# Attention row maxima: Relu of score differences for part of the second half, and 512-column dummy products behind each early row score

## The chip, the cores and the metric

One Trainium2 chip, 8 cores, one launch. The time is device microseconds of the slowest core. The batch has two sequences; four cores work on each, and every one of the four does the layers below for the whole sequence by itself (only the last layer is shared out), so no core waits for another. Each core has TensorE (PE; PEld are its weight loads), VectorE (DVE), ScalarE (ACT), GpSimd (POOL) and SyncE (SP, which issues most DMAs).

## The reference, cut to what matters

Four layers follow each other. The second and the third are multi-head attention with 16 heads of 16 columns over 1024 tokens of width 256, each with an MLP; the change lies in the attention that these two share.

```python
qkv = (h @ Wqkv + bqkv).reshape(B, L, 3, H, HD)
q, k, v = jnp.moveaxis(qkv, 2, 0)
scale = HD ** (-0.5)
attn = jnp.einsum('blhd,bmhd->bhlm', q, k) * scale
attn = jax.nn.softmax(attn, axis=-1)
out = jnp.einsum('bhlm,bmhd->blhd', attn, v).reshape(B, L, D)
```

The kernel subtracts each row's largest score before the exponential, as softmax does, so that maximum has to be found first.

## The kernel before, in words

`attention` (from line 2497) runs twice. Heads are taken four at a time (HG), queries in halves of 512 (HALF): that makes NH = 8 pieces h, each of four heads and one half of the queries, two to a group of heads. A piece has eight steps, one for each 128 keys; so there are 64 steps. Queries and keys lie in stacks of bf16 rows: an even head in partitions 0 to 47, an odd one in 64 to 111.

**Two passes.** The row pass finds the maxima. Its tile is a unit: 128 queries of a head against 512 keys, a product of 512 columns on PE (`row_scores`, L2680) into one of three PSUM banks (the ring 0, 1, 7), then a `tensor_reduce` on DVE (L2796). A row of 1024 keys takes two units, a piece 32. The key pass has the scores the other way round (`key_scores`, L2710), where the maximum comes in as a 49th row (the shift row) of the query stack; ACT takes the exponential of two heads at a time (L2848), and PE multiplies by the values (`values`, L2726).

**How piece 0 differs.** Nothing can be hidden behind a key pass yet, so ACT helps. For a pair of row groups (an even and an odd head) PE forms the product with the first 512 keys minus that with the last 512 (`spread`, L2695: keys, then the negated keys `minus_k`, added up in PSUM). ACT writes the Relu of it, 1024 columns, to `above` (L2878). One unit for the last 512 keys then suffices: DVE adds it to `above` and takes the maximum in a single operation (L2793, called a fold here), because max(a, b) = b + Relu(a - b). There are eight pairs (FIRST_PAIRS) and 16 folds.

**The order** is written out by hand, for every engine alike. `early` (the fills of step -1) is 16 units of piece 0, 14 of piece 1 (AHEAD_UNITS), and behind the second of these the turn of piece 0: DVE negates the 16 maxima (`negate`, L2807), PE transposes them (L2663), ACT copies them (L2863), and two DMAs, one of SP and one of ACT, write the shift rows (L2594). Those must have landed (`row_in`) before step 0. FIRST_FILLS mixes pairs and tiles on PE. Each tile waits until the one three places before it in the ring was read. From step 0 on, a step issues the two key scores, the values of the step before and four more units (STEP_UNITS), in STEP_ORDER. So units run ahead of the key pass until all 240 are done, in step 52.

**Dummies.** PE also computes products that nobody reads: ten transposes at the start, then `warm_halves` (L2744): one product of 512 columns in the even rows and one in the odd rows. One such two stands behind each tile once all pairs are issued, three more ahead of the turn.

## Time and profile before

| what | us |
|---|---|
| two runs | 926.18 and 931.53, median 928.85 |
| the profiled execution | 929.87, of which the span of its slowest core (7) is 928.3 |
| spans of cores 0 to 7 | 915.1, 924.5, 923.5, 920.4, 922.4, 921.8, 922.6, 928.3 |
| busy on core 7 | PE 677.0, DVE 656.9, ACT 537.6, POOL 257.0 |

The profile shows one execution, and its page the slowest core; other views can be asked for any core. A row of the timeline is a run of like instructions on one engine: when it starts, how long it lasts, and in brackets how long the engine was idle before it and for whom. PEclk is the granted share of TensorE's full clock.

### The profile page before, as it was taken

The page shows a single profiled execution, that of the slowest core. Times are in us where ns is not written, and L with a number is a line of the kernel's source. Part 1 is how long each engine was busy: PE and PEld are TensorE (multiplying, and loading weights), DVE is VectorE, ACT ScalarE, POOL GpSimd, SP SyncE. Part 2 cuts the span into 40 slices and gives each one's busy share as a digit, 9 for nine tenths or more (in the row PEclk, how much of TensorE's full clock was granted, in tenths as well). Part 3 has the DMA queues.
Part 4 walks back from the last instruction along what each step waited for, and adds up shares of the span by engine and source line. Part 5 has one row for each costly group of instructions (what it writes and reads, how often), then busy time and mean ns, then how long its engine had stood idle before and what let it go on. Part 6 is the DMA issues. An engine that isn't in the chain of part 4 may idle for free. (4 is left out here: it accounts for less than half of the span.)

```text
span 928.3 us, 16572 instructions; the slowest of 8 cores (915.1 to 928.3 us)
## 1 busy us (share of the span) xinstructions
PE 677.0 (73%) x5148; PEld 334.8 (36%) x5148; DVE 656.9 (71%) x1373; ACT 537.6 (58%) x674; POOL 257.0 (28%) x246
## 2 busy tenths in 40 slices
PE   1234574144768999999974887799999998466876
PEld 0112233122534333333342476433333334244464
DVE  3676756877775999999417468579999952787622
ACT  4867863136934488777852624437777786263422
POOL 1121326445644004000002833400540000354433
PEclk9657787557978999999987997779999999787997
DMA  8994000021034101000004003410100000211000
GB/s 262 336 320 157 8 1 1 0 73 75 1 103 110 36 2 36 2 2 1 2 2 109 39 1 112 111 36 1 37 2 2 2 2 2 66 82 41 1 1 12
DMA packets 18468, 50.77 MB, mean 55 GB/s; under 512 B 3904, under 2 KB 10957, under 8 KB 15950
## 3 DMA queue, kind: packets, MB, share of 16 engines
q1 hardware_dynamic: 18376, 49.70, 17.5%
q8 instruction: 45, 0.74, 0.3%
q14 instruction: 39, 0.32, 0.1%
q10 hardware_dynamic: 8, 0.00, 0.0%
HBM read 45.16 MB, written 4.47 MB: 53 GB/s over the span
## 5 line engine op out<-in xcount | busy, mean ns | idle before, releaser
L2848 ACT ACTIVATE arena<-ps 128x1024 f32<-128x1024 f32 x256 | 247.6, 1022 | 77.9 <-PE ps L2710 77.6
L2796 DVE TENSOR_REDUCE arena<-ps 128x1 f32<-128x512 f32 x448 | 275.8, 683 | 15.5 <-PE ps L2680 13.7
L2726 PE MATMUL ps<-arena 128*32 128x256 f32 x2048 | 159.9, 392 | 3.4 <-ACT arena L2848 1.4
L2680 PE MATMUL ps<-arena 48*128 48x512 bf16 x480 | 155.9, 397 | 2.8 <-DVE arena L2793 1.4
L2710 PE MATMUL ps<-arena 49*128 49x512 bf16 x512 | 115.7, 384 | 4.6 <-ACT arena L2848 4.1
L2680 PEld LDWEIGHTS ps<-arena 48*128 48x128 bf16 x480 | 41.4, 94 | 129.2 <-issue 126.1
L2010 POOL TENSOR_TENSOR arena<-arena,neghalf 128x4 f32<-128x4 f32 (+1 forms) x12 | 16.9, 1406 | 243.9 <-DVE arena L1973 110.3
L2144 PE MATMUL ps<-arena,w 128*128 128x512 bf16 (+1 forms) x244 | 61.8, 419 | 17.1 <-DVE arena L2136 15.5
L2726 PEld LDWEIGHTS ps<-arena 128*32 128x32 f32 x2048 | 43.5, 108 | 71.3 <-issue 66.0
L2642 POOL COPY arena<-arena 128x64 f32<-128x64 f32 x64 | 11.6, 236 | 165.6 <-PE ps L2726 165.3
L1399 PE MATMUL ps<-ident,arena 128*128 128x128 f32 x108 | 20.2, 346 | 46.5 <-DVE arena L1295 18.1
L1787 PE MATMUL ps<-ident,arena 128*128 128x128 f32 x160 | 24.4, 302 | 36.0 <-PEq L1230 9.7
L2144 PE MATMUL ps<-w,arena 128*128 128x256 bf16 x380 | 44.9, 279 | 5.2 <-DVE arena L2283 1.5
L2144 PEld LDWEIGHTS ps<-arena,w 128*128 128x128 bf16 x244 | 27.0, 113 | 48.7 <-issue 32.9
L2144 PEld LDWEIGHTS ps<-w,arena 128*128 128x128 bf16 x380 | 37.7, 100 | 11.9 <-issue 6.6
L1813 PE MATMUL ps<-w,arena 128*128 128x512 bf16 x96 | 29.3, 452 | 15.4 <-DVE arena L1633 10.0
L2710 PEld LDWEIGHTS ps<-arena 49*128 49x128 bf16 x512 | 29.9, 93 | 27.6 <-issue 22.2
L2814 DVE RECIPROCAL arena<-ps 128x16 f32<-128x16 f32 x16 | 4.0, 251 | 49.6 <-PE ps L2735 49.6
L157 PE MATMUL ps<-ident 128*128 128x128 f32 x270 | 33.4, 280 | 5.9 <-PEq L2197 4.7
L1787 PEld LDWEIGHTS ps<-ident,arena 128*128 128x128 f32 x160 | 19.9, 156 | 43.9 <-issue 43.7
L2130 ACT ACT_TABLE_LOAD x6 | 7.7, 1283 | 46.2 <-PE ps L1399 43.3
L1399 PEld LDWEIGHTS ps<-ident,arena 128*128 128x128 f32 x108 | 16.4, 180 | 49.7 <-issue 49.1
(396 smaller groups left out, 1221.7 us busy)
## 6 DMA issues: line engine op xcount, KB each, us to landing
arena<-in_ada_w SPq DMA_DIRECT2D x6, 1536.0 KB, 21.5
arena<-in_w SPq DMA_DIRECT2D x7, 1024.0 KB, 11.9
arena<-qk SPq DMA_DIRECT2D x72, 64.0 KB, 2.2
qk<-arena SPq DMA_DIRECT2D x16, 256.0 KB, 2.5
arena<-in_cond_w SPq DMA_DIRECT2D x1, 3584.0 KB, 13.9
arena<-in_w SPq DMA_DIRECT2D x3, 768.0 KB, 8.1
arena<-in_w SPq DMA_DIRECT2D x1, 2048.0 KB, 25.4
arena<-in_ada_w SPq DMA_DIRECT2D x1, 1792.0 KB, 10.0
```

What stands on the lines that cost most here:

```text
L157: nc.tensor.transpose(m.ps[:, bank * BANK:bank * BANK + P], m.ident[:, :], m.ident[:, :])
L1399: mm = nc.tensor.transpose(m.ps[:, bank + t * P:bank + (t + 1) * P], src[:, t, k * P:(k + 1) * P], m.ident[:, :])
L1787: mm = nc.tensor.transpose(m.ps[:, bank + t * P:bank + (t + 1) * P], src[:, t, :], m.ident[:, :])
L1813: mm = nc.tensor.matmul(m.ps[:, base + j * BANK:base + (j + 1) * BANK], ints[:, c % 2, k, t * P:(t + 1) * P], w_up[:, k, cols], start=(k = ...
L2010: pool.tensor_tensor(rstd[:, c % 2, 0:n], ve[:, c % 2, 0:n], m.neghalf[:, 0:n], ALU.pow).then_inc(rstd_ready.sem, 1)
L2144: mm = nc.tensor.matmul(out, lhs, rhs, start=(j == 0), stop=(j == n - 1))
L2642: ins = pool.tensor_copy(v_st[:, i % 2, t, :, 0:HD], v[:, b * TB + t, hg * HG * HD:(hg + 1) * HG * HD].rearrange("p (j d) -> p j d", j=HG))
L2680: return nc.tensor.matmul(m.ps[:, bank:bank + BANK], q_st[rows, s, j // 2, q * P:(q + 1) * P], k_st[rows, s, j // 2, half * BANK:(half + 1 ...
L2710: mm = nc.tensor.matmul(m.ps[:, bank:bank + BANK], k_st[rows, s, r, t * P:(t + 1) * P], q_st[rows, s, r, q * HALF:(q + 1) * HALF], start=T ...
L2726: mm = nc.tensor.matmul(m.ps[32 * j:32 * j + 32, PV_BANK + cols.start:PV_BANK + cols.stop], v_st[:, h // 2 % 2, t, j, :], prob[:, step % S ...
L2796: nc.vector.tensor_reduce(maxes[:, h % 2, col, half:half + 1], m.ps[:, bank:bank + BANK], AX.X, ALU.max).then_inc(maxed.sem, 1)
L2848: nc.scalar.activation(prob[:, step % SLOTS, 2 * r:2 * r + 2, :].rearrange("p j n -> p (j n)"), m.ps[:, (2 + 2 * r) * BANK:(4 + 2 * r) * B ...
```

## The change

Piece 1's first four pairs are done as piece 0 does all of its own: difference on PE, Relu on ACT, fold on DVE. So there are 12 early pairs (EARLY_PAIRS) and 24 early units, all of them folds, in place of 16 folds and 14 plain ones; a stage has 232 units and not 240. From step 0 on, four units to a step as before. `above` keeps eight places: a Relu of piece 1 waits until the fold eight pairs before it is done. `maxes` is filled with a low value at the start, as folded rows write only one of the two halves.

On ACT the order is Relu 0 to 9, the copy and the DMA of piece 0's turn, Relu 10 and 11, then the exponentials. On PE the dummies change: `warm_rows` is one product of 512 columns in the even rows (partitions 0 to 47), into the bank of the values; one stands behind every early tile (25 of them), and eight more (WARM_LAST) ahead of step 0. The dummies in both row halves go. The turns of pieces 1 to 6 are due one unit earlier (TURN_BEHIND). The bias addition on POOL is written in another place of the loop but stays in the same place of POOL's order; key scores get their banks from a list that holds pairs too, and come out in the same banks.

```diff
-STEP_UNITS = UNITS // TB
 STEP_ORDER = (("keys", 0), "tile", ("keys", 1), ("values", 0), "tile", "tile", ("values", 1), "tile")
...
 
 
 FIRST_UNITS = HG * TQ
-FIRST_PAIRS = FIRST_UNITS // 2
+ROW_PAIRS = FIRST_UNITS // 2
+AHEAD_PAIRS = 4
+EARLY_PAIRS = ROW_PAIRS + AHEAD_PAIRS
+STEP_UNITS = 4
 LOWEST = -3.0e38
 
-WARM_ROWS, WARM_FIRST, WARM_UNIT, WARM_TURN, WARM_END = 20, 10, 1, 3, 10
-AHEAD_UNITS = 14
-TURN_BEHIND = 4
-
-FIRST_FILLS = ("pair",) * 2 + ("unit",) + ("unit", "unit", "pair") * (FIRST_PAIRS - 2) + ("unit",) * 3
+WARM_ROWS, WARM_FIRST, WARM_UNIT, WARM_LAST, WARM_END = 20, 10, 1, 8, 10
+TURN_BEHIND = 3
+
+FIRST_FILLS = ("pair",) * 2 + ("tile",) + ("tile", "tile", "pair") * (EARLY_PAIRS - 2) + ("tile",) * 4
...
+
+    row_units, last_of, folded_pairs = [], [], []
+    for h in range(NH):
+        for pair in range(ROW_PAIRS):
+            folded = h == 0 or (h == 1 and pair < AHEAD_PAIRS)
+            for half in (1,) if folded else (0, 1):
+                row_units += [(h, first_col(pair, odd), half, (len(folded_pairs), odd) if folded else None) for odd in range(2)]
+            if folded:
+                folded_pairs.append((h, pair, len(row_units)))
+        last_of.append(len(row_units))
+    units, n_pairs = len(row_units), len(folded_pairs)
 
...
     fills = {step: [] for step in range(-1, steps)}
     done, last_turn = 0, steps
+    upto = 2 * EARLY_PAIRS
     for step in fills:
-        upto = min(FIRST_UNITS + STEP_UNITS * (step + 1) + AHEAD_UNITS, units)
+        if step >= 0:
+            upto = min(upto + STEP_UNITS, units)
...
+    scores = [("pair", n) for n in range(EARLY_PAIRS)]
+    for step in range(steps):
+        scores += [("keys", 2 * step), ("keys", 2 * step + 1)]
+    score_slot = {x: n for n, x in enumerate(scores)}
+
+    def score_bank(x):
+        return (2 + 2 * (score_slot[x] % 2)) * BANK
...
@@ -2644,6 +2659,8 @@
                     if t < TB - 1:
                         m.pool_chain.mark(ins)
                 ins.then_inc(v_copied.sem, 1)
+                if i == 1:
+                    add_output_bias(pool, m, layer)
...
+            def wait_scores_read(x):
+
+                if score_slot[x] >= 2:
+                    what, j = scores[score_slot[x] - 2]
+                    pe.wait_ge(*{"pair": pair_read, "keys": exped}[what].upto(j + 1))
+
+            def spread(x):
+
+                h, pair, _ = folded_pairs[x[1]]
+                i, s, q = h // 2, h // 2 % STACKS, h % 2
+                wait_scores_read(x)
+                if (h, pair) == (1, 0):
+                    pe.wait_ge(*stack_in[0].upto(16 * LOADS // 2))
                 for n in range(2):
-                    if n and pair == 0:
-                        pe.wait_ge(*negated.upto(1))
+                    if n:
+                        pe.wait_ge(*negated.upto(i + 1))
                     for odd in range(2):
-                        bank, col = (2 + 2 * (pair % 2) + odd) * BANK, first_col(pair, odd)
+                        bank, col = score_bank(x) + odd * BANK, first_col(pair, odd)
                         j, t = divmod(col, TQ)
-                        rows = slice(HALF_ROWS * odd, HALF_ROWS * odd + SHIFT)
-                        keys = minus_k[rows, j // 2, :] if n else k_st[rows, 0, j // 2, 0:HALF]
-                        mm = nc.tensor.matmul(m.ps[:, bank:bank + BANK], q_st[rows, 0, j // 2, t * P:(t + 1) * P], keys,
+                        rows, at = slice(HALF_ROWS * odd, HALF_ROWS * odd + SHIFT), (q * TQ + t) * P
+                        keys = minus_k[rows, j // 2, :] if n else k_st[rows, s, j // 2, 0:HALF]
+                        mm = nc.tensor.matmul(m.ps[:, bank:bank + BANK], q_st[rows, s, j // 2, at:at + P], keys,
                                               start=(n == 0), stop=(n == 1))
                 mm.then_inc(pair_mm.sem, 1)
...
-            def warm_halves(n):
-                pe.wait_ge(*pair_read.upto(FIRST_PAIRS - 1))
+            def warm_rows(n):
+
                 for _ in range(n):
-                    for odd in range(2):
-                        rows = slice(HALF_ROWS * odd, HALF_ROWS * odd + SHIFT)
-                        bank = (2 + odd) * BANK
-                        nc.tensor.matmul(m.ps[:, bank:bank + BANK], q_st[rows, 0, 0, 0:P], k_st[rows, 0, 0, 0:HALF], start=True, stop=True)
+                    nc.tensor.matmul(m.ps[:, PV_BANK:PV_BANK + HALF], q_st[0:SHIFT, 0, 0, 0:P], k_st[0:SHIFT, 0, 0, 0:HALF],
+                                     start=True, stop=True)
...
             pe.wait_ge(*stacks.first_in.upto(16 * 3 * LOADS // 2))
             tiles, pair = list(early), 0
             for what in FIRST_FILLS:
                 if what == "pair":
-                    spread(pair)
+                    spread(("pair", pair))
                     pair += 1
                 else:
                     fill(tiles.pop(0))
-                    if pair == FIRST_PAIRS:
-                        warm_halves(WARM_UNIT)
-            for x in tiles:
-                if x[0] == "turn":
-                    warm_halves(WARM_TURN)
-                fill(x)
-                warm_halves(WARM_UNIT)
-            pe.wait_ge(*pair_read.upto(FIRST_PAIRS))
+                    warm_rows(WARM_UNIT)
+            assert not tiles and pair == EARLY_PAIRS
+            warm_rows(WARM_LAST)
             for step in range(steps):
 
...
+                h, col, half, folded = row_units[u]
                 bank = ring_bank(x)
                 dve.wait_ge(*s_mm.upto(u + 1))
-                if h == 0:
-                    dve.wait_ge(*pair_read.upto(u // 2 + 1))
-                    more = above[:, u // 2, u % 2, :]
+                if folded:
+                    n, odd = folded
+                    dve.wait_ge(*pair_read.upto(n + 1))
+                    more = above[:, n % ROW_PAIRS, odd, :]
                     nc.vector.tensor_tensor_reduce(more, m.ps[:, bank:bank + BANK], more, 1.0, LOWEST, ALU.add, ALU.max,
-                                                   accum_out=maxes[:, 0, col, 0:1]).then_inc(maxed.sem, 1)
-                    return
-                nc.vector.tensor_reduce(maxes[:, h % 2, col, half:half + 1], m.ps[:, bank:bank + BANK], AX.X, ALU.max).then_inc(maxed.sem, 1)
+                                                   accum_out=maxes[:, h % 2, col, 0:1]).then_inc(maxed.sem, 1)
+                else:
+                    nc.vector.tensor_reduce(maxes[:, h % 2, col, half:half + 1], m.ps[:, bank:bank + BANK], AX.X,
+                                            ALU.max).then_inc(maxed.sem, 1)
...
+            ch.link(dve, nc.vector.memset(maxes, LOWEST))
             dve.wait_ge(*stacks.first_in.upto(16 * 3 * LOADS // 2))
-            whole = HALF_ROWS + SHIFT
-            nc.vector.tensor_scalar(minus_k[0:whole, :, :], k_st[0:whole, 0, :, HALF:L], -1.0, None, ALU.mult).then_inc(negated.sem, 1)
+            negative_keys(nc.vector, 0).then_inc(negated.sem, 1)
             for n, x in enumerate(early):
...
 
         @block.scalar
         def _(act):
+            def relu(n):
+                x = ("pair", n)
+                act.wait_ge(*pair_mm.upto(n + 1))
+                if n >= ROW_PAIRS:
+                    act.wait_ge(*maxed.upto(folded_pairs[n - ROW_PAIRS][2]))
+                bank = score_bank(x)
+                nc.scalar.activation(above[:, n % ROW_PAIRS, :, :].rearrange("p j n -> p (j n)"), m.ps[:, bank:bank + L],
+                                     ACT.Relu).then_inc(pair_read.sem, 1)
+
...
             m.act_chain.link(act, nc.scalar.activation(max_t[:, 0, 0:1], m.ones[:, 0:1], ACT.Exp))
-            for pair in range(FIRST_PAIRS):
-                act.wait_ge(*pair_mm.upto(pair + 1))
-                bank = (2 + 2 * (pair % 2)) * BANK
-                nc.scalar.activation(above[:, pair, :, :].rearrange("p j n -> p (j n)"), m.ps[:, bank:bank + L], ACT.Relu).then_inc(pair_read.sem, 1)
+            for n in range(EARLY_PAIRS - 2):
+                relu(n)
             act.wait_ge(*qk_out1.upto(0))
-            for x in early:
-                if x[0] == "turn":
-                    read_maxima(x[1])
+            read_maxima(0)
+            for n in range(EARLY_PAIRS - 2, EARLY_PAIRS):
+                relu(n)
             for step in range(steps):
                 exps(step)
                 for x in fills_of(step):
```

## Rows read from the trace of the kernel before

**Rows 1.** the cores view, two cores: span, mean granted clock.

```profile
core 0: 915.1 us, clock 0.897
...
core 7: 928.3 us, clock 0.860
```

**Rows 2.** groups by line, core 7, first stage: busy us, mean ns, idle.

```profile
L2796 DVE TENSOR_REDUCE arena<-ps 128x1 f32<-128x512 f32 x224 | 137.9, 683 | 6.2 <-PE ps L2680 5.3
...
L2878 ACT ACTIVATE arena<-ps 128x1024 f32<-128x1024 f32 x8 | 8.0, 1024 | 3.9 <-PE ps L2695 3.9
```

**Rows 3.** windows, core 7: us, busy PE, PEld, DVE, ACT, POOL, PEclk.

```profile
300.00:304.00 4.00, 4.00 (x21) 1.66 (x20) 3.82 (x12) 1.50 (x2) 1.21 (x1) 0.50 0.00 0
...
400.00:440.00 40.00, 39.68 (x380) 13.38 (x378) 38.46 (x68) 30.23 (x34) 0.00 (x0) 1.00 0.01 2
452.00:462.00 10.00, 8.66 (x102) 3.34 (x101) 0.00 (x0) 9.46 (x12) 0.00 (x0) 1.00 0.01 2
```

**Rows 4.** timeline, core 0, first stage: start us, us, engine, line.

```profile
288.31 0.43 DVE L2822 TENSOR_SCALAR arena<-arena 112x1024 bf16<-112x1024 bf16 x1 [3.34 <-DMA arena<-qk]
...
290.55 0.69 DVE L2793 CUSTOM_DVE_ANT_0 arena<-ps,arena 128x512 f32<-128x512 f32 x1 [1.81 <-ACT arena L2878]
...
294.58 0.67 PE L2695 MATMUL ps<-arena 48*128 48x512 bf16 x4
...
299.72 0.69 DVE L2793 CUSTOM_DVE_ANT_0 arena<-ps,arena 128x512 f32<-128x512 f32 x1
...
300.07 1.11 PE L2744 MATMUL ps<-arena 48*128 48x512 bf16 x8
...
300.52 0.17 DVE L2807 TENSOR_REDUCE arena<-arena 128x16 f32<-128x16 f32 x1
...
301.12 0.60 PE L2663 MATMUL ps<-ident,arena 128*4 128x128 f32 x4
...
302.36 7.86 DVE L2796 TENSOR_REDUCE arena<-ps 128x1 f32<-128x512 f32 x13 [0.44 <-PE ps L2680]
...
302.48 1.44 ACTq L2594 DMA_DIRECT2D arena<-arena  x1
...
308.33 0.45 PE L2710 MATMUL ps<-arena 49*128 49x512 bf16 x2
```

**Rows 5.** timeline, core 7, first stage.

```profile
290.38 0.43 DVE L2822 TENSOR_SCALAR arena<-arena 112x1024 bf16<-112x1024 bf16 x1 [4.58 <-DMA arena<-qk]
...
299.30 1.32 PE L2695 MATMUL ps<-arena 48*128 48x512 bf16 x4
...
303.13 0.18 PEld L2744 LDWEIGHTS ps<-arena 48*128 48x128 bf16 x2 [0.16 <-issue]
303.31 0.17 DVE L2807 TENSOR_REDUCE arena<-arena 128x16 f32<-128x16 f32 x1
...
303.55 0.18 PEld L2744 LDWEIGHTS ps<-arena 48*128 48x128 bf16 x2 [0.25 <-issue]
...
306.75 18.75 DVE L2796 TENSOR_REDUCE arena<-ps 128x1 f32<-128x512 f32 x31 [2.05 <-PE ps L2680]
```

**Rows 6.** timeline, core 7, second stage.

```profile
590.45 0.43 DVE L2822 TENSOR_SCALAR arena<-arena 112x1024 bf16<-112x1024 bf16 x1 [5.35 <-DMA arena<-qk]
...
593.84 0.69 DVE L2793 CUSTOM_DVE_ANT_0 arena<-ps,arena 128x512 f32<-128x512 f32 x1 [2.97 <-ACT arena L2878]
...
608.55 10.34 DVE L2796 TENSOR_REDUCE arena<-ps 128x1 f32<-128x512 f32 x17 [2.35 <-PE ps L2680]
```

**Rows 7.** windows, core 7, second stage.

```profile
605.00:609.00 4.00, 4.00 (x20) 1.42 (x18) 1.66 (x3) 0.59 (x1) 0.00 (x0) 0.50 0.01 4
...
618.00:622.00 4.00, 4.00 (x25) 0.79 (x24) 2.72 (x5) 1.70 (x3) 0.00 (x0) 0.50 0.00 0
```

**Rows 8.** line 2594 on ACT, core 7: ns min/median/max, first, last start.

```profile
L2594 ACTq DMA_DIRECT2D arena<-arena x2: 599/900/1200, 306.8 to 608.2; - x2
```

**Rows 9.** DMA issues on the page: count, KB each, us to landing.

```profile
arena<-qk SPq DMA_DIRECT2D x72, 64.0 KB, 2.2
```

More of the change, by code:

```diff
@@ L2556, in attention @@
             fills[step].append(("unit", u))
-            h, n = divmod(u - FIRST_UNITS, UNITS)
-            if u >= FIRST_UNITS and n + 1 == (TURN_BEHIND if h else 2):
-                fills[step].append(("turn", h))
+            h = row_units[u][0]
+            if h and u + 1 == last_of[h - 1] + (TURN_BEHIND if h > 1 else 2):
+                fills[step].append(("turn", h - 1))
             if u == units - 1:
@@ L2667, in fill @@
                     return
-                h, col, half = unit_at(x[1])
+                h, col, half, _ = row_units[x[1]]
                 i = h // 2
-                if h == 1 and x[1] == last_of(0):
-                    pe.wait_ge(*stack_in[0].upto(16 * LOADS // 2))
-                if h and h % 2 == 0 and x[1] == last_of(h - 1):
+                if h and h % 2 == 0 and x[1] == last_of[h - 1]:
                     pe.wait_ge(*stack_in[i % STACKS].upto(loaded(i % STACKS, i // STACKS + 1)))
@@ L2894, in attention @@
     loads = [len([i for i in range(NG) if i % STACKS == s]) for s in range(STACKS)]
[L2895 removed]
+    S.close(s_mm=units, maxed=units, pair_mm=n_pairs, pair_read=n_pairs, negated=1, neg_ready=NH, max_turned=NH, max_read=NH, st_mm=2 * steps,
             exped=2 * steps, pv_mm=steps, ot_ready=NH, o_turned=NH, normed=NH, v_copied=NG, preset=2, ones_set=2,
```

34 lines of the change are left out of this document (11 added, 23 removed).

## Prediction, made before the changed kernel ran

> **What bounds the kernel now.** I read the cores first. No core waits for another, so the time is that of the slowest, core 7, which has both a longer span and a lower mean clock than core 0 [rows 1]. Next came the groups by line, cut to one attention stage: 224 plain units of 0.68 us on DVE, little idle time before them, while the eight Relus of ACT have idle time around them [rows 2]. The windows then say which part is bound by what. In the middle of a stage DVE is busy 38.46 of 40 us; in the last twelve steps it has nothing left and ACT is busy 9.46 of 10 [rows 3]. So DVE sets the pace from the first fold until the last unit, ACT after that. Last came the timelines of the opening, on core 0, whose clock stayed full there [rows 4], and on core 7, which ran it at half clock, 1.2 GHz, between 300 and 304 [rows 3, 5].
>
> I count from T, the start of the key negation (L2822). Core 0, first stage [rows 4]: first fold at T+2.24 (290.55 less 288.31), last of 16 at T+11.41, so one each 0.61; maxima negated at T+12.21; turn at T+12.81; unit 18 at T+14.05. Thirteen plain units from there take 7.86, one each 0.60, and the last of them, unit 30, the first of step 0, starts at T+21.23 (302.36 + 7.86 - 0.68 - 288.31). The key scores go out at T+20.02.
>
> **The change part by part.** *DVE.* Sixteen plain units of piece 1 become eight folds: 16 x 0.60 - 8 x 0.61 = 4.7 us less a stage, the most that can be won with the clock as it is. Of these, 14 units stood in the opening: 14 x 0.60 - 8 x 0.61 = 3.5. The other two stood in step 52, which ACT bounds anyway; they give nothing. From step 0 on 208 units follow in 52 steps in either kernel, then twelve steps that ACT bounds. So what counts is when the first unit of step 0 (30 before, 24 after) starts on DVE, and whatever is gained there should stay to the end.
>
> *After the negation, at full clock.* Before, eight dummy halves (300.07 to 301.18) stood ahead of the turn [rows 4]. Now PE waits for it: turn at T+12.45. From the turn to the DMA of the shift rows it is 1.36 [rows 4], so T+13.81. That DMA occupies ACT for 1.2 us in the first stage and 0.6 in the second [rows 8], and Relu 10 stands behind it: it starts at T+15.0 or T+14.4, takes 1.02 [rows 2], and Relu 11 follows. On PE a dummy and pair 10 come between the turn and unit 18, which DVE has at about T+14.15. Folds 18 and 19 end at T+15.4; fold 20 waits for Relu 10, until T+16.1 (first stage) or T+15.5; Relu 11 is in time. Fold 23 ends at T+18.6 or T+18.0. PE sends unit 23 when fold 20 is done, about T+16.95 or T+16.35, and then runs nine dummies one after another in the same rows. One costs 0.21 at full clock, half of the 0.42 from weight load to weight load at half clock [rows 5]; with unit 23 that is 2.1. Key scores at T+19.05 or T+18.45; unit 24 on DVE 0.7 later, T+19.75 or T+19.15. DVE is idle 1.15 for the dummies. The gain: 21.23 - 19.75 = 1.5 in the first stage, 2.1 in the second. That is 3.5, less 0.8 or 0.15 for Relu 10, less 1.2 for the dummies.
>
> The Trainium skill (TensorE: Matmul & The Clock Gate, section Part 3: Packing small matmuls — row/col tiling) speaks against such a chain: by it a weight load overlaps a running product only in another row group, and the dummies are all in one. Rows of before: eight halves, four to a row half, took 1.11, so 0.28 each with the last one's way out [rows 4], which has no room for 0.21 and a load of 0.09 [rows 5] in turn; but they alternate, and no row shows a chain in one half. By the page nine dummies cost 0.8 more a stage and the forecast below would be 922.7; I go by the row.
>
> *The clock.* On core 7 the four products of a pair took 1.32 [rows 5] where they took 0.67 on core 0 [rows 4]; the negation came at T+12.93; the eight halves and a slower turn held unit 18 until T+16.37, and unit 30 started at T+23.6 (306.75 + 12 x 0.60 - 290.38). In the second stage the first fold was at T+3.39, 1.15 later than on core 0, unit 18 at T+18.10, unit 30 at T+25.3 [rows 6]. The dummies now stand behind the early units from the first on, where PE had been idle between products on both cores. If that keeps the clock full on core 7 through the opening, unit 24 starts at T+19.75 and at T+19.15+1.15 = T+20.3. The gain there is 23.6 - 19.75 = 3.8 and 25.3 - 20.3 = 5.0, together 8.8. I take this, as PE's idle time in the opening falls on every core.
>
> *The folds' own loop.* A pair's Relu must be done four folds (2.44) after the fold that lets its unit go. On that path lie now a unit and a dummy (0.21 each), the pair (0.67), Relu (1.02) and three handovers of 0.1 to 0.2 (estimates from fold to negation, 0.11 [rows 4]): 2.4 to 2.7. It just fits, or costs up to 0.06 a fold, 1.5 a stage; I take nothing, as the same sum without the dummy is 2.2 to 2.5 and core 0 shows no lag. At half clock the dummy adds 0.21 more and the whole path 3.5 or more: then each fold is about 0.1 later than before (0.42 over four).
>
> *At nothing:* the other Relus (ACT idle), the fill of `maxes` (DVE idle 3.34 before the negation [rows 4]), and the queries of the second half, wanted 1 us earlier but loaded since the stage's start in 2.2 a load [rows 9]. The shift rows' landing isn't in the rows; by the loads it is T+16.0, ahead of the dummies' end; at most it is 5.85, from DMA to key scores [rows 4], which would cost 0.6 to 1.2 a stage. The turns due one unit earlier: PE waits for the negation with two units queued for DVE, 1.2 us of cover; without it each of six turns could cost a unit, 3.6 a stage.
>
> **Sum.** The profiled execution took 929.87, 1.57 of it outside the span and 1.0 above the median of the runs. 929.87 - 8.8 = 921.1. Core 7 stays the slowest by my count, or near it: the others lose less but started from 4 to 13 us below.
>
> **The rivals.** *The clock falls all the same* (the change doesn't do that part). For it: core 7 begins its second stage 1.15 late [rows 6], before any dummy of this kind can run; against it: the half clock of the first stage came after the units had begun, where the dummies now stand [rows 3, 5]. Some ten folds at 0.1 more: negation T+14.0, unit 18 about 3.0 later (without the halves, with pair and dummy at half clock), unit 24 another 5.6 later, T+22.6: gain 1.0, and 1.6 in the second stage. 929.9 - 2.6 = 927.
>
> *The second fall goes too.* In its second stage core 7 was back at half clock from 618 to 622, in the first steps, with DVE busy only 2.72 of 4 [rows 7], where 3.85 is the usual share [rows 3]: 1.1 lost there, some 2 in all with its edges. Nine dense dummies right ahead may prevent it. 921 - 2 = 919.
>
> *Slower: PE becomes the bound of the opening.* The place is the nine dummies ahead of step 0, which every key score and unit 24 stand behind; the point is whether the clock is still at half when they start, near T+17. On core 7 it was, in the second stage, from 605 to 609, T+14.6 to T+18.6 [rows 7]; the halves that ran there went two by two, these don't. Then they and unit 23 cost 2.1 more, six folds 0.1 each, the pairs 0.4: T+25.8, 2.2 later than unit 30 was. Two stages: 4.4, and first steps at half clock another 1 or so: 935. Against it: PE has little idle time from the turn on, in either stage.
>
> **How the numbers follow.** Forecast 921: 0.45. Clock falls all the same, 927: 0.22. Second fall gone, 919: 0.20. Slower, 935: 0.13. Downwards the bound is 919 less the dummies' 1.2 and Relu 10's waits (about 3.4 together over two stages), 915.5, and the two runs of before lie 5.35 apart; I put 914. Upwards the second case with half of that spread gives 930, and its handover bound a little more: 931. That leaves out the slower case and the tails, 0.2. Two per cent, about what a measurement of this kernel can tell from no change, is 18.6 us; no case reaches 910.3 or 947.4 by itself, so faster by more has 0.03, slower by more 0.02.
>
> **What would show it.** Right: 24 folds and 208 plain units a stage; Relu 10 right behind ACT's DMA; the first plain unit of step 0 near T+19.75 and T+20.3 on core 7; key scores behind the last dummy, with 1 us of idle DVE ahead of unit 24; the four products of a pair at 0.67 all through the opening. Wrong: pairs at 1.3 and folds 0.7 or more apart (PE bounds the opening), a half clock in the windows right after the first key scores, or unit 24 early and the last exponential not (then DVE doesn't set the pace of the steps, and this sum has no base).

## The result, and the profile after

The changed kernel is slower, by about 1%. Its median is 946.70 us against 930.89 for the kernel before in the same measurement. Some executions of any version are disturbed and longer, which lifts plain medians (below, those of e2, e7 and e14 above all), so the ratios, here and below, are of undisturbed executions alone: 1.010 here, 95% interval 1.0056 to 1.0145. The profiled execution took 936.31. The forecast was 921 with a range of 914 to 931: wrong in sign.

The cores view, some lines: span and mean granted clock, to be set beside [rows 1].

```profile
core 2: 914.5 us, clock 0.897
core 3: 934.7 us, clock 0.872
core 4: 917.0 us, clock 0.898
core 5: 930.9 us, clock 0.879
```

The kernel got uneven: the best core is as fast as the best before, the worst is 20.2 us behind it (before, 13.2). In the page's groups the change did what it says, 24 folds, 208 plain units and 33 dummies a stage:

```profile
L2814 DVE TENSOR_REDUCE arena<-ps 128x1 f32<-128x512 f32 x416 | 257.8, 683 | 18.8 <-PE ps L2695 15.8 <-issue 0.3
...
L2811 DVE CUSTOM_DVE_ANT_0 arena<-ps,arena 128x512 f32<-128x512 f32 x48 | 31.5, 690 | 14.1 <-PE ps L2695 11.2 <-ACT arena L2867 2.7
L2765 PE MATMUL ps<-arena 48*128 48x512 bf16 x66 | 30.8, 536 | 0.0
```

**A stage at full clock.** The timeline of core 4, second stage, where the clock stayed at 2.4 GHz until T+157 (T, as before, is the start of the key negation, here 586.43). It answers to [rows 4].

```profile
586.43 0.43 DVE L2608 TENSOR_SCALAR arena<-arena 112x1024 bf16<-112x1024 bf16 x1 [0.97 <-DMA arena<-qk]
...
598.80 0.17 DVE L2826 TENSOR_REDUCE arena<-arena 128x16 f32<-128x16 f32 x1
...
599.12 0.60 PE L2680 MATMUL ps<-ident,arena 128*4 128x128 f32 x4 [0.27 <-DVE arena L2826]
...
600.47 0.60 ACTq L2611 DMA_DIRECT2D arena<-arena  x1
...
601.23 1.94 ACT L2867 ACTIVATE arena<-ps 128x1024 f32<-128x1024 f32 x2 [0.84 <-PE ps L2719]
...
603.25 1.41 PEld L2765 LDWEIGHTS ps<-arena 48*128 48x128 bf16 x8
603.25 1.68 PE L2765 MATMUL ps<-arena 48*128 48x512 bf16 x7
...
604.57 0.39 PE L2734 MATMUL ps<-arena 49*128 49x512 bf16 x1
...
605.91 1.29 DVE L2814 TENSOR_REDUCE arena<-ps 128x1 f32<-128x512 f32 x2 [0.98 <-PE ps L2695]
```

Negation at T+12.37, turn 12.69, ACT's DMA 14.04, Relu 10 at 14.80, key scores 18.14, unit 24 at T+19.48 after 0.98 of idle DVE: the order and the times of the forecast, within 0.4. (The key scores at 18.14 are a first product that overlaps the last two dummies; the next follows the last dummy, at T+18.77.) In the first stage core 6, also at full clock, has unit 24 at T+20.35, 0.6 later than the forecast's 19.75.

**A stage that enters at half clock.** Core 3, second stage (T = 590.69): windows (busy PE, PEld, DVE, ACT, POOL, then PEclk), then DVE's and PE's timelines.

```profile
590.00:600.00 10.00, 10.00 (x45) 3.82 (x44) 5.21 (x15) 4.99 (x6) 8.36 (x20) 0.55 0.38 100
600.00:610.00 10.00, 10.00 (x40) 3.30 (x38) 6.66 (x20) 5.12 (x5) 1.20 (x1) 0.50 0.01 2
610.00:620.00 10.00, 10.00 (x33) 3.36 (x32) 5.20 (x16) 3.66 (x4) 0.00 (x0) 0.50 0.27 75
620.00:630.00 10.00, 9.90 (x59) 2.55 (x57) 5.94 (x10) 5.36 (x6) 0.00 (x0) 0.58 0.01 5
```

```profile
598.08 0.69 DVE L2811 CUSTOM_DVE_ANT_0 arena<-ps,arena 128x512 f32<-128x512 f32 x1 [0.42 <-PE ps L2695]
...
599.09 0.69 DVE L2811 CUSTOM_DVE_ANT_0 arena<-ps,arena 128x512 f32<-128x512 f32 x1 [0.31 <-ACT arena L2867]
...
600.21 0.69 DVE L2811 CUSTOM_DVE_ANT_0 arena<-ps,arena 128x512 f32<-128x512 f32 x1 [0.42 <-PE ps L2695]
...
609.55 0.17 DVE L2826 TENSOR_REDUCE arena<-arena 128x16 f32<-128x16 f32 x1
...
617.01 3.62 PE L2765 MATMUL ps<-arena 48*128 48x512 bf16 x8
...
620.01 0.60 PE L2734 MATMUL ps<-arena 49*128 49x512 bf16 x1
...
622.45 0.69 DVE L2814 TENSOR_REDUCE arena<-ps 128x1 f32<-128x512 f32 x1 [3.70 <-PE ps L2695]
```

PE is at 1.2 GHz for 37.5 us, though busy in all but 0.1 of them; two folds take 2.13 (600.21 less 598.08) in place of 1.22, and unit 24 comes at T+31.76. The stage's last copy of output (L2884, called its end below) is at T+196.4, on core 4 at T+184.0, on core 0 before at T+182.9.

**The fall that replaced the first one.** Thirteen of the 16 stages (eight cores, two each) run at half clock for 6.8 to 10.2 us from T+17 to T+20. Core 1, second stage (T = 591.7), windows:

```profile
609.00:613.00 4.00, 4.00 (x15) 1.25 (x13) 1.63 (x5) 0.89 (x1) 0.00 (x0) 0.56 0.48 141
613.00:617.00 4.00, 3.91 (x25) 0.98 (x24) 2.98 (x6) 2.99 (x4) 0.00 (x0) 0.50 0.03 8
...
605.00:609.00 4.00, 3.54 (x23) 1.48 (x20) 3.25 (x11) 2.57 (x4) 0.00 (x0) 1.00 0.19 51
```

DVE, at 3.25 of 4 before the eight dummies, has 1.63 in the window with their end and the key scores, and 2.98 in the first steps.

**The last turn.** In step 52 DVE has its last units and the last negation; PE waits there. First core 4 after, then core 0 before, at the same place:

```profile
743.29 0.18 DVE L2826 TENSOR_REDUCE arena<-arena 128x16 f32<-128x32 f32 x1 [0.18 <-DVE arena L2814]
743.62 0.27 PE L2683 MATMUL ps<-ident,arena 128*16 128x128 f32 x1 [1.39 <-DVE arena L2826]
...
744.42 1.02 ACT L2877 ACTIVATE arena<-ps 128x1024 f32<-128x1024 f32 x1 [1.02 <-PE ps L2734]
```

```profile
743.35 0.19 DVE L2807 TENSOR_REDUCE arena<-arena 128x16 f32<-128x32 f32 x1 [0.18 <-DVE arena L2796]
743.43 1.97 ACT L2848 ACTIVATE arena<-ps 128x1024 f32<-128x1024 f32 x2 [0.27 <-PE ps L2710]
...
743.69 0.27 PE L2666 MATMUL ps<-ident,arena 128*16 128x128 f32 x1 [0.41 <-DVE arena L2807]
```

PE idles 1.39 where it idled 0.41, the key scores behind the turn come late, and ACT, the bound there, idles 1.02 where it idled 0.27. On six stages a half clock of 3.4 us follows at T+157 to T+162.

**What core 7 kept of its gain.** The forecast was worked out on core 7. Its unit 24 and its last copy of output after the change, first stage (T = 292.69), then second (T = 590.34):

```profile
313.94 2.48 DVE L2814 TENSOR_REDUCE arena<-ps 128x1 f32<-128x512 f32 x4 [2.12 <-PE ps L2695]
...
481.19 0.60 ACT L2884 ACTIVATE arena<-ps 128x512 f32<-128x512 f32 x1 [1.39 <-PE ps L2750]
...
611.03 2.48 DVE L2814 TENSOR_REDUCE arena<-ps 128x1 f32<-128x512 f32 x4 [2.19 <-PE ps L2695]
...
777.81 0.60 ACT L2884 ACTIVATE arena<-ps 128x512 f32<-128x512 f32 x1 [1.39 <-PE ps L2750]
```

Unit 24 comes at T+21.25 and T+20.69, so 2.3 and 4.7 us ahead of unit 30 before: 7.0 of the 8.8 forecast. But the stages end at T+188.5 and T+187.5, where they ended at T+185.3 and T+189.8 before: 0.9 later in all. So 7.9 us were lost behind unit 24: 3.5 in the last 24 exponentials (25.6 and 25.7 in place of 23.9), 2.7 in the first 16 steps, where the first stage is at half clock from T+18.7 to T+28.9, 1.2 in the 36 steps between, and 0.4 from unit 24 to the first exponential.

### The profile page after: what moved, and what is told of

It reads as the page before. It is cut to its first block and busy times, and to the rows that moved or that the text cites. A ratio compares the mean times of both kernels' runs of the same rounds, so it can differ in the third digit from the quotient of the medians.

```text
span 934.7 us, 16574 instructions; the slowest of 8 cores (914.5 to 934.7 us)
## 1 busy us (share of the span) xinstructions
PE 684.4 (73%) x5146; PEld 334.8 (36%) x5146; DVE 652.2 (70%) x1375; ACT 547.3 (59%) x682; POOL 257.4 (28%) x246
## 5 line engine op out<-in xcount | busy, mean ns | idle before, releaser
L2814 DVE TENSOR_REDUCE arena<-ps 128x1 f32<-128x512 f32 x416 | 257.8, 683 | 18.8 <-PE ps L2695 15.8
L2695 PE MATMUL ps<-arena 48*128 48x512 bf16 x464 | 146.7, 402 | 3.8 <-DVE arena L2811 1.5
L2734 PE MATMUL ps<-arena 49*128 49x512 bf16 x512 | 122.5, 390 | 4.7 <-ACT arena L2877 3.7
L2695 PEld LDWEIGHTS ps<-arena 48*128 48x128 bf16 x464 | 38.4, 95 | 123.1 <-issue 122.0
L1399 PE MATMUL ps<-ident,arena 128*128 128x128 f32 x108 | 20.2, 346 | 46.4 <-DVE arena L1295 18.1
L1813 PE MATMUL ps<-w,arena 128*128 128x512 bf16 x96 | 31.7, 479 | 14.9 <-DVE arena L1633 9.5
L2811 DVE CUSTOM_DVE_ANT_0 arena<-ps,arena 128x512 f32<-128x512 f32 x48 | 31.5, 690 | 14.1 <-PE ps L2695 11.2
L1787 PEld LDWEIGHTS ps<-ident,arena 128*128 128x128 f32 x160 | 21.1, 162 | 43.1 <-issue 42.8
## 6 DMA issues: line engine op xcount, KB each, us to landing
arena<-in_ada_w SPq DMA_DIRECT2D x1, 1792.0 KB, 10.2
```

Of the source, the lines that this page charges most:

```text
L1399: mm = nc.tensor.transpose(m.ps[:, bank + t * P:bank + (t + 1) * P], src[:, t, k * P:(k + 1) * P], m.ident[:, :])
L1787: mm = nc.tensor.transpose(m.ps[:, bank + t * P:bank + (t + 1) * P], src[:, t, :], m.ident[:, :])
L1813: mm = nc.tensor.matmul(m.ps[:, base + j * BANK:base + (j + 1) * BANK], ints[:, c % 2, k, t * P:(t + 1) * P], w_up[:, k, cols], start=(k = ...
L2695: return nc.tensor.matmul(m.ps[:, bank:bank + BANK], q_st[rows, s, j // 2, q * P:(q + 1) * P], k_st[rows, s, j // 2, half * BANK:(half + 1 ...
L2734: mm = nc.tensor.matmul(m.ps[:, bank:bank + BANK], k_st[rows, s, r, t * P:(t + 1) * P], q_st[rows, s, r, q * HALF:(q + 1) * HALF], start=T ...
L2811: nc.vector.tensor_tensor_reduce(more, m.ps[:, bank:bank + BANK], more, 1.0, LOWEST, ALU.add, ALU.max, accum_out=maxes[:, h % 2, col, 0:1] ...
```

## The experiments

All times are medians; each ratio is against the kernel before on the same chip. The counts are of the 16 stages in each profiled execution, from the granted clock; "from T" means beginning within 2 us of T and lasting 20 us or more. The last three columns are means over 16 stages, counted from T.

| run | us | ratio, 95% interval | half clock from T | from T+2..15 | from T+15..30 | negation | first unit of step 0 | end |
|---|---|---|---|---|---|---|---|---|
| before (profile) | 930.89 | 1 | 0 (5 of 3.4 us) | 11 | 9 | 13.1 | 23.2 | 186.4 |
| the change | 946.70 | 1.010, 1.0056 to 1.0145 | 1 | 0 | 13 | 12.8 | 21.7 | 187.2 |
| e1, last turn later | 938.72 | 1.0047, 1.0021 to 1.0072 | 4 | 0 | 7 | 14.0 | 23.4 | 187.2 |
| e2, all rows from the turn | 949.37 | 1.0081, 1.0043 to 1.0119 | 5 | 0 | 0 | 14.5 | 25.0 | 188.4 |
| e3, none before the turn | 939.98 | 1.0116, 1.0031 to 1.0200 | 4 | 12 | 0 | 13.2 | 25.0 | 190.5 |
| e4, without the eight | 935.94 | 1.0052, 1.0011 to 1.0092 | 6 | 0 | 9 | 14.8 | 22.4 | 188.0 |
| e5, all rows throughout | 947.23 | 1.0175, 1.0138 to 1.0213 | 4 | 0 | 0 | 17.9 | 28.2 | 191.8 |
| e6, every second tile | 926.26 | 0.9944, 0.9921 to 0.9967 | 3 | 0 | 0 | 13.1 | 20.9 | 183.5 |
| e7, before with new dummies | 958.73 | 1.0106, 1.0054 to 1.0157 | 1 | 15 | 0 | 12.9 | 26.3 | 190.0 |
| e8, as e5 with four | 943.89 | 1.0152, 1.0111 to 1.0194 | 3 | 0 | 0 | 17.3 | 26.5 | 189.2 |
| e9, e6 and 36 at the entry | 920.57 | 0.9909, 0.9873 to 0.9944 | 0 | 0 | 0 | 12.7 | 20.2 | 183.0 |
| e10, from the turn only | 936.53 | 1.0059, 1.0036 to 1.0081 | 3 | 13 | 0 | 13.2 | 25.9 | 189.9 |
| e11, change and 36 | 930.41 | 0.9995, 0.9974 to 1.0016 | 0 | 0 | 10 | 12.7 | 21.0 | 185.9 |
| e12, even rows in e6 | 930.25 | 1.0012, 0.9982 to 1.0042 | 2 | 2 | 0 | 13.0 | 22.0 | 184.9 |
| e13, before and 36 | 929.59 | 0.9967, 0.9946 to 0.9987 | 0 | 13 | 11 | 13.2 | 23.5 | 186.9 |
| e14, e6 and 30 | 930.43 | 0.9882, 0.9852 to 0.9913 | 0 | 0 | 0 | 12.3 | 19.7 | 182.3 |
| e15, three repairs | 925.30 | 0.9934, 0.9909 to 0.9958 | 0 | 0 | 0 | 12.7 | 20.9 | 183.3 |

**The last turn (e1).**

```diff
-TURN_BEHIND = 3
+TURN_BEHIND = 4
...
-                last_turn = step + 1
+                last_turn = step + 2
```

> The changed kernel with the turns of pieces 1 to 6 due one unit later (TURN_BEHIND 4, as before the change) and the turn of the last piece in step 53, not 52. Theory A: the turns cost 0.19 us a piece (steps with a turn take 2.91 in place of 2.51 and the next 2.59 for 2.82) and the last one 1.1 us (step 3.31 to 4.5 in place of 2.2, ACT and PE idle until DVE has finished its last three units and the negation). Then the time from the exponentials of step 16 to the last one falls from 120.0 (121.3 on cores where the clock falls near T+161) to about 119 on every core, and no core has a half clock near T+161: about 1.1 to 2.4 us less a stage, 2 to 5 us less in all. Rival B: the steps are longer because the units stand in another place of each step, not because of the turns; then 120 stays.

PE no longer waits for the negation at the last turn, so the last 24 exponentials of a stage take 23.5 us on all cores (24.4 or 25.7 with the change, 23.9 before), and the half clock near T+160 is gone. On the four second stages that stayed at full clock, unit 24 is at T+19.5 and the end at T+181.6 to T+181.8. The core 0 rows, second stage:

```profile
751.58 0.19 DVE L2826 TENSOR_REDUCE arena<-arena 128x16 f32<-128x32 f32 x1 [0.18 <-DVE arena L2814]
...
752.16 0.28 PE L2683 MATMUL ps<-ident,arena 128*16 128x128 f32 x1
```

The 36 steps ahead of that stayed at 95.65 (94.98 before, 95.64 with the change), so these 0.7 do not come from where the turns of pieces 1 to 6 stand; their cause stays open.

**The fall at T+17 to T+20 (e2, e4, e7).** In e2 the dummies from the turn on run over partitions 0 to 111, not in the even rows alone; e4 leaves the eight out; e7 is the kernel before with the change's dummies in place of its own. The edits of e2, e4 and e7:

```diff
+            def warm_all_rows(n):
+                for _ in range(n):
+                    nc.tensor.matmul(m.ps[:, PV_BANK:PV_BANK + HALF], minus_k[0:HALF_ROWS + SHIFT, 0, 0:P], minus_k[0:HALF_ROWS + SHIFT, 0, :],
+                                     start=True, stop=True)
...
-                    warm_rows(WARM_UNIT)
+                    (warm_all_rows if len(tiles) < len(early) - FIRST_UNITS - 2 else warm_rows)(WARM_UNIT)
-            warm_rows(WARM_LAST)
+            warm_all_rows(WARM_LAST)
```

```diff
-WARM_ROWS, WARM_FIRST, WARM_UNIT, WARM_LAST, WARM_END = 20, 10, 1, 8, 10
+WARM_ROWS, WARM_FIRST, WARM_UNIT, WARM_LAST, WARM_END = 20, 10, 1, 0, 10
```

```diff
...
                     fill(tiles.pop(0))
-                    if pair == FIRST_PAIRS:
-                        warm_halves(WARM_UNIT)
+                    warm_rows(WARM_UNIT)
             for x in tiles:
-                if x[0] == "turn":
-                    warm_halves(WARM_TURN)
                 fill(x)
-                warm_halves(WARM_UNIT)
+                warm_rows(WARM_UNIT)
+            warm_rows(WARM_LAST)
```

> The changed kernel with the dummies from the turn on (7 behind tiles, 8 ahead of step 0) as products over partitions 0 to 111, not 0 to 47; those before the turn as they are. Theory A: the half clock that begins between T+17 and T+20 on 13 of 16 stages comes because the array's other rows stand idle there; it goes, the first unit of step 0 starts near T+19.5 and the first 16 exponentials take 20 us in place of 21.8: about 3 us less a stage. Rival B: the clock falls after a long dense stretch, whichever rows are used; then it falls as often, and the time is that of the changed kernel or more.

> The changed kernel without the eight dummies ahead of step 0. Theory A: they don't hold the clock; the half clock comes at about the same place, key scores go out as soon as unit 23 is out, near T+16.6, the first unit of step 0 starts without the gap of 1.15 us or more, near T+18.5 to T+19.5; 1 to 2.5 us less a stage. Rival C: they shorten the half clock in the first steps; without them it begins earlier or lasts longer, the first 16 exponentials take 23 us or more and the time is not less.

> The kernel before (16 folds and 14 plain units in the opening, turns as they were) with its dummies replaced by the changed kernel's: one in the even rows behind each early tile and eight ahead of step 0. Theory A (the loss lies in the dummies and their rows, not in the four pairs): the first fall at T+4 to T+9 goes, half clock appears at T+17 to T+21 on most stages, some of the 16 stages run 30 us or more of half clock from T; with 6 tiles more than the changed kernel's and no gain of 3.5, first unit of step 0 at T+22 to T+23, time 938 to 950. Rival B (the four pairs keep PE full, and they hold the clock down): no stage is at half clock from T for more than 15 us, time 926 to 932.

In e2 no stage fell there; core 2, second stage (T = 587.43), 0.8 us nearer to T than the first two windows of core 1 above:

```profile
604.00:608.00 4.00, 4.00 (x21) 1.44 (x20) 2.23 (x8) 0.57 (x2) 0.00 (x0) 1.00 0.50 137
608.00:612.00 4.00, 3.43 (x30) 0.95 (x27) 3.83 (x7) 3.56 (x4) 0.00 (x0) 1.00 0.13 38
```

DVE has 3.83 in the first steps, not 2.98. Without the eight (e4) the fall stays on nine stages; in e7, with six more even-row dummies behind plain units, it comes already at T+12 to T+14 on all 15 stages that did not enter at half clock for long, and stays 17 to 24 us. (Theory A had it at T+17 to T+21.) In the change, e4 and e7 alike the pairs, which use both row halves, had been issued some us earlier, and the dummies worked in the even rows alone. None of the seven other profiles with dummies over all rows from the turn on and some ahead of it (e5, e6, e8, e9, e12, e14, e15) has a half clock that begins between T+15 and T+30; e3, e7 and e10 have none there because their stages are at half clock already. So the dummies' rows decided this fall, or their operands: those over all rows also multiply other data (`minus_k`), which no run separates. Of e2's stages that did not enter at half clock, the second ones end at T+183.7 to T+183.8, where the change's that fell end at T+184.6 to T+187.5, though e2's unit 24 came at T+20.6, not at T+19.5 as expected. Yet e2 as a whole is no faster than the change: in its profile five stages entered at half clock.

**The half clock from T (e3, e5, e8, e10, e6, e12).** e3 and e10 have no dummies before the turn, e5 and e8 have them over all rows behind each tile, e6 over all rows behind each second one, e12 the same in the even rows up to the turn. e10, e6, e12 and e8 also have four in place of eight ahead of step 0 (over all rows, as in e5), and the last turn a step later. The line behind each early tile, in e3; e5 and e8; e6; e10; e12:

```diff
-                    warm_rows(WARM_UNIT)
+                    if len(tiles) < len(early) - FIRST_UNITS - 2:
+                        warm_rows(WARM_UNIT)
...
+                    warm_all_rows(WARM_UNIT)
...
+                    if len(tiles) % 2 or len(tiles) < len(early) - FIRST_UNITS - 2:
+                        warm_all_rows(WARM_UNIT)
...
+                    if len(tiles) < len(early) - FIRST_UNITS - 2:
+                        warm_all_rows(WARM_UNIT)
...
+                    if len(tiles) < len(early) - FIRST_UNITS - 2:
+                        warm_all_rows(WARM_UNIT)
+                    elif len(tiles) % 2:
+                        warm_rows(WARM_UNIT)
```

> The changed kernel without the 18 dummies before the turn of piece 0; those from the turn on stay. Theory A: half clock comes back between T+4 and T+9 on some ten of 16 stages, as before the change, but the negation is then only some 0.7 later (T+13) and no stage has it at T+18.9, since PE doesn't bind the opening without these dummies; the half clock near T+17 to T+20 stays wherever the first one has not just ended. Rival B (dense stretch): no half clock near T+17.

> The changed kernel with every dummy of the opening (the one behind each of the 25 early tiles and the eight more) over all rows, partitions 0 to 111, in place of the even rows alone; counts and places unchanged. Theory A (a stage that enters its opening at half clock stays there because its added products lie in one row half, which becomes PE's bound, and only work over the whole array brings the clock back): no stage runs 34 us or more at half clock from T on; the half clock that starts near T lasts at most some 15 us, the one at T+17 to T+20 is gone as it was with all rows from the turn on; negation at T+12.4 to T+14 on all 16 stages, the first unit of step 0 at T+19.5 to T+21.5, the slowest core's span near 930, time 930 to 934. Rival B (such a stage stays at half clock because PE is full there, whatever rows its products take: a dummy over all rows then waits for both halves and makes the two halves work in turn): 4 to 6 stages again at half clock from T for 34 us or more, their negation later still than the T+18.9 measured, T+20 to T+24, their end past T+198, time 945 to 955.

> As the run with all dummies over all rows, but behind only every second early tile before the turn (behind each from the turn on), four in place of eight ahead of step 0, and the last turn one step later. Theory A: at half clock PE has 1.07 a fold to do with a dummy behind each tile; with half as many it has some 0.96, and with rows of both halves the clock returns; no stage stays at half clock for 30 us; first unit of step 0 at T+18.5 to T+20.5; with the last turn later the tail is 23.5; time 922 to 928. Rival B: half as many dummies leave PE idle time before the turn, and the first clock fall of the kernel before (T+4 to T+9) comes back on most stages: negation T+13, exponentials from T+21, time 928 to 934.

> As the run with all dummies over all rows, one behind each early tile, but four in place of eight ahead of step 0 and the last turn one step later. Theory A: like that run, but the first unit of step 0 some 0.8 earlier, T+18.7 to T+20.7, and the tail 23.5 in place of 24.9; time 922 to 928. Rival B: 4 to 6 of 16 stages at half clock from T for 34 us, ending past T+195: time 938 to 948.

> As the run with all-row dummies behind every second early tile, with none before the turn (all rows behind each early tile from the turn on, four ahead of step 0, last turn one step later): the pairs with the kernel before's habit of no dummies among its folds. Theory A (some work behind the folds is needed, and the place counts): the first fall comes back at T+4 to T+10 on 10 or more of the 16 stages, negation T+12.9 to T+13.7, first unit of step 0 at T+20.5 to T+22; stages that enter at half clock are back by T+4; stage ends 183 to 186, time 922 to 930. Rival B (the pairs with their full turn keep the clock by themselves): negation T+12.2 on nearly all, time 915 to 921.

> As the run with all-row dummies behind every second early tile, but the nine of them that stand before the turn take the even rows alone (those from the turn on stay over all rows). Theory A (before the turn the count of dummies decides, as PE is the bound at half clock, and rows of both halves matter only from the turn on): like that run, negation T+12.2 at full clock, stages that enter at half clock have it for some 20 us with negation T+17, time 922 to 930. Rival B (rows of both halves matter there too): the half clock from T lasts 30 us or more, as in the changed kernel, the stage ends past T+194, or the first fall at T+4 to T+10 returns; time 932 to 945.

My theory A fell in e5: all rows did not end the half clock, which lasted 30.7 to 41 us on four stages, with PE at its worst. Its core 3, second stage, a window and two folds (1.08 and 1.94 apart, so 3.02 for two):

```profile
599.00:605.00 6.00, 6.00 (x17) 1.18 (x16) 2.80 (x8) 2.05 (x2) 0.00 (x0) 0.50 0.00 0
```

```profile
591.99 0.69 DVE L2817 CUSTOM_DVE_ANT_0 arena<-ps,arena 128x512 f32<-128x512 f32 x1 [1.23 <-PE ps L2695]
...
593.07 0.69 DVE L2817 CUSTOM_DVE_ANT_0 arena<-ps,arena 128x512 f32<-128x512 f32 x1 [0.38 <-PE ps L2695]
...
595.01 0.69 DVE L2817 CUSTOM_DVE_ANT_0 arena<-ps,arena 128x512 f32<-128x512 f32 x1 [1.23 <-PE ps L2695]
```

That is seven products of 0.43 for two folds, where the even rows have five: a product over all rows seems to keep both halves waiting. PE binds even at full clock there: negation at T+15.3 on 12 stages, 2.9 late. In e8 three stages had it for 41 to 47.8 us, and theory A's 922 to 928 missed too. With half as many (e6) it is T+12.2 at full clock, and a stage that enters at half clock leaves it after 20.5 us with the negation at T+17.1: this beats the kernel before. None before the turn (e3, e10) is worse again: 12 and 13 stages fall at T+3.6 to T+13.4 and stay for 17 to 31 us. Theory A's forecast for e10, 922 to 930, missed too (936.5). e12 is undecided: three short entries of 3.4 us speak for A, two of 34 us and two falls at T+5 for B.

**The entry (e9, e11, e13, e14, e15).** Ahead of T, PE ends the projections with 20 dummy transposes, is idle, and computes ten more. In e11 the 20 are 36 and nothing else is changed (the edit below); e13 does that to the kernel before; e9 and e14 are e6 with 36 and 30; e15 is the change with 36, e2's rows and e1's last turn.

```diff
-WARM_ROWS, WARM_FIRST, WARM_UNIT, WARM_LAST, WARM_END = 20, 10, 1, 8, 10
+WARM_ROWS, WARM_FIRST, WARM_UNIT, WARM_LAST, WARM_END = 36, 10, 1, 8, 10
```

> As the run with all-row dummies behind every second early tile (926.3), with 36 in place of 20 of the dummy transposes that stand at the end of the projections, where PE is idle for 1.8 to 2.8 us right ahead of T in the second stage. Theory A (the half clock that starts at T-1 to T+0.6 follows from that idle time): no stage of the 16 at half clock within T-2 to T+10, negation T+12.2 on all, stages end at T+181.7 to T+182.7, all spans 910 to 914, time 914 to 919. Rival B (the fall near T follows from something else, for instance the long sparse stretch of the layer before): 2 to 5 of the second stages still at half clock from T for 20 us and ending past T+188, time 921 to 927.

> The changed kernel with 36 in place of 20 dummy transposes at the end of the projections and nothing else. Theory A: no stage is at half clock from T for over 30 us any more (4 to 5 of 16 had it in three of four runs with dummies behind each early tile, 1 of 16 in the changed kernel's profile); half clock at T+17 to T+20 stays on most stages and the last turn's wait stays, so stages end at T+184 to T+188, slowest span 918 to 926, time 924 to 930. Rival B: one or more second stages still end past T+194, time 936 to 948 as before.

> The kernel before with 36 in place of 20 dummy transposes at the end of the projections and nothing else. Theory A (the half clock from T hurts the changed kernel because its dummies fill PE, so the entry alone is worth little to the kernel before, whose half clock at T-1 ended by T+2.4): the falls at T+4 to T+9 and near T+24 stay, negation T+12.2 to T+13.3, stage ends near 186, time 926 to 931, ratio 0.995 to 1.000. Rival B (what the last but one version gained over the kernel before came from the entry, and the change itself gives nothing): negation T+12.2 to T+12.7 on nearly all stages, time 919 to 924.

> As the version with all-row dummies behind every second early tile and 36 transposes at the entry (920.6), with 30 of them. Theory A: 36 delayed the first pair by 0.5 on some 10 of 16 stages (first fold T+2.76 in place of T+2.24); with 30 the delay goes and 1.2 of the 1.8 to 2.8 us of idle time is still filled; no half clock from T; stages end T+181.8 to T+182.7, time 918.5 to 920.5. Rival B (30 leave too much idle time): 1 to 4 second stages at half clock from T for 20 us, ending past T+188: time 924 to 927.

> The changed kernel with three repairs: 36 transposes at the entry, dummies over all rows from the turn on, the last turn one step later. Dummies behind each early tile and eight ahead of step 0 stay as the change has them, in the even rows before the turn. Theory A (the three losses are separate and add up): no half clock from T, none at T+17 to T+20, none at T+161; first unit of step 0 at T+20.6 to T+21.2, tail 23.5, stages end T+182.8 to T+183.8, time 919 to 924. Rival B (dummies behind each tile are too many in themselves): one or more stages at half clock from T for 30 us, ending past T+195, time 930 to 945.

PE's timeline ahead of T, core 3, second stage: the change, then e11. In brackets is the idle time at issue.

```profile
584.78 2.35 PE L157 MATMUL ps<-ident 128*128 128x128 f32 x20
589.55 1.28 PE L157 MATMUL ps<-ident 128*128 128x128 f32 x10 [2.43 <-PEq L2197]
```

```profile
584.43 4.09 PE L157 MATMUL ps<-ident 128*128 128x128 f32 x36
588.94 1.28 PE L157 MATMUL ps<-ident 128*128 128x128 f32 x10 [0.41 <-PEq L2197]
```

Of the 80 stages of these five runs none entered at half clock; of the 192 in the other twelve profiles 50 did, 36 of them for 20 us or more. PE's longest idle time in the 6 us ahead of T was 2.4 us (median) on those 50, 1.2 on the other 142, and is 0.3 on the 80. The change with a fuller entry is as fast as the kernel before (e11), so its loss against that kernel was this half clock; against that kernel with the same entry (e13) some 0.3% seems left, and e11 still has the fall at T+17 to T+20 on ten stages and the wait of the last turn. Rival B of e13 fell: to the kernel before the entry is worth 0.33%, as its falls at T+4 and T+24 stay. In e15 the three repairs work together: 0.9934, and no half clock in any opening. The times expected of e9 (914 to 919) and e15 (919 to 924) were 1 to 2 us too low. e14 has the lowest ratio, 0.9882 (0.9852 to 0.9913), but from two executions and not clear of e9's. Windows of its core 4, second stage (T = 587.53):

```profile
587.00:597.00 10.00, 9.66 (x59) 4.02 (x57) 7.67 (x24) 7.84 (x9) 8.52 (x20) 1.00 0.37 99
597.00:607.00 10.00, 9.90 (x51) 3.51 (x51) 8.12 (x27) 5.84 (x7) 1.06 (x1) 1.00 0.21 56
607.00:617.00 10.00, 9.43 (x89) 2.95 (x86) 9.75 (x17) 8.09 (x9) 0.00 (x0) 1.00 0.10 27
```

DVE has 7.67 of 10 where core 3 above had 5.21, and the stage ends at T+181.8.

## Why the prediction was wrong

**The sum at full clock held, up to unit 24.** Unit 24 at T+19.48 against a forecast of T+19.15, key scores 18.14 against 18.45, Relu 10 14.80 against 14.4. Seven products of the chain in one row half took 1.68, 0.38 of it the last one's own [the full-clock stage above], so 0.22 from one to the next: the row's 0.21 held. By the Trainium skill (TensorE: Matmul & The Clock Gate, section Part 3: Packing small matmuls — row/col tiling) a weight load overlaps a running product only in another row group. With that, as weighed in the prediction, each would have needed 0.09 more; these rows do not show it.

**"The clock" failed.** I took a gain of 8.8 from keeping PE busy through the opening. The first fall did go, on 15 of 16 stages. But the step took busy time alone as what counts. In the rows, the half clock stayed where PE was busy with hardly a gap, for 37.5 us on core 3, and a new fall came where the dummies worked in one row half. The 1.15 that core 7 came late in its second stage [rows 6] was carried over unchanged; it was an entry at half clock, of the kind that the dense opening then did not leave on core 3. The kernel before had such entries on five second stages, and each lasted 3.4 us. What ends a half clock in this opening is not settled: neither all rows (e5) nor no dummies before the turn (e10) did, half as many did sooner (e6). By the Trainium skill (TensorE: Matmul & The Clock Gate, section What's actually happening) the throttled state is the default, and activity releases it. Core 3's stage does not agree: PE busy 10.00 of 10 in three windows running, at a granted 0.50 to 0.55.

**"The folds' own loop" was mis-sized.** At half clock I priced a fold at 0.1, from the path of one pair through PE, ACT and DVE. The price was PE's own work: for two folds the even rows have two products of a pair, one unit and two dummies, five in all at 0.43 from one to the next (the eight dummies at 617.01 took 3.62, the last one's own 0.63 off is 2.99, for seven), so 2.14. Measured: 2.13, that is 0.46 a fold over 0.61, not 0.1. So the slower rival had the right engine but too late a place, the nine dummies, and too small a price: it begins at the first fold and costs 12.3 to unit 24, where I had 6 (T+25.8 against T+19.75). That its 935 lies near the profiled 936.31 is luck: the slowest core had this in one stage of two, and lost the rest to the fall at T+17 and behind unit 24.

**"They give nothing" and "at nothing" missed below zero.** Two units and the last turn in step 52 were counted as free because ACT bounds there. The turn stands among the keys that ACT waits for: 0.5 to 1.8 us a stage, 1.0 of it idle ACT in the rows, with a fall of the clock behind it on six stages. e1 took it back. With the 0.7 in the steps, even the stage at full clock ended at T+184.0 and not ahead of before's 182.9, although unit 24 was 1.75 earlier. "Whatever is gained there should stay" was wrong by that, and on core 7 by 7.9 us. So two things failed: what came behind unit 24 took the gain that was forecast, and the long entry at half clock made the kernel slower than before (without it, in e11, the two are level). All the signs of being wrong that the prediction named came: pairs and folds slow on core 3, a half clock right after the first key scores on 13 stages, and unit 24 early with a late end.

**Core 7 the slowest** failed with the clock: in each of the 11 profiles with a long entry the slowest core is one that has it, and which core that is differs from profile to profile.

The idea of the change was sound, but what the folds themselves are worth is not shown. With its three losses removed the kernel is 0.7% faster (e15), with fewer dummies 1.2% (e14); the entry alone gives the kernel before 0.3% (e13), and no run gives that kernel e14's dummies. At full clock the gain is small: e14's second stages end at T+181.7 to T+182.3 and its first at T+182.4 to T+183.1, before's stages at full clock, both first ones, at T+182.9. The rest goes with the falls, which e14 does not have: with them before's stages end at T+186.4 on the mean.

## What to carry to other kernels

Before filling an engine to hold its clock, price the filler at the lower clock as throughput, per row half and per unit of the loop that it sits in: here five products of 0.43 against two folds of 0.61. Look first at what the engine does right ahead of the dense part, since a state that it enters with may last through all of it; 1.7 us more of work there (16 transposes, e11) decided what 33 dummies behind it could not. And a unit moved into a stretch that another engine bounds is not free if that engine's next input is issued behind it.

## What was not expected of the hardware

Half clock under full work: 37.5 us on core 3 with PE busy 10.00 of 10 in three windows running; up to 47.8 us in e8.

A third level of the granted clock: in e9 two cores of one die ran at 0.81 for some 80 us from T-22 and T-25 on, while the other six were at 1.00 in their openings. Core 2 there (T = 592.6), windows in and behind that stretch:

```profile
590.00:600.00 10.00, 9.64 (x60) 5.18 (x59) 4.80 (x15) 5.87 (x7) 6.58 (x19) 0.81 0.30 76
655.00:665.00 10.00, 9.90 (x97) 3.19 (x94) 9.89 (x18) 8.30 (x10) 4.74 (x11) 1.00 0.29 80
```

Those two stages ended 4 to 5 us later (T+186.8). The Trainium skill (TensorE: Matmul & The Clock Gate, section Seeing it yourself) names such a level, 13/16, for a whole die. Here only two of its cores show it.
